# Moving the sta_lo subtractions from GpSimd to VectorE, and ordering the first loads anew

### What is the reference?

```python
h = relu(layernorm(x))
out = relu(concat([h, einsum('bid,bij->bjd', h, adj) / adj.sum(-1)[:, :, None]]) @ W.T + b)
x = x + out
h = relu(layernorm(x))
for i, (W, b) in enumerate(params):          # three layers
    h = h @ W + b
    nh = h / maximum(norm(h), 1e-12)
    h = einsum('bpq,bqc->bpc', adj * einsum('bij,bkj->bik', nh, nh), h)
    if i == 2: h = relu(h)
return x + h
```

### Which lines change?

The subtraction that makes `sta_lo` is taken out of GpSimd's list and put into VectorE's, at the same slots, behind `nrm` and ahead of `E_bn`. The slots by which the loads of adj_t are sorted change for the first two graphs: 1, 1, 7 and 11 for the four pairs of graph 0 (before: -8, -6, -4, -2), and 14, 16, 18, 20 for those of graph 1 (before: 0, 2, 4, 6). The first three adj pairs of graph 0 are sorted at -16, -14 and -12, its fourth at 2, and those of graph 1 at 4, 6, 8 and 10, before and after alike.

```diff
                     free = -99 if g < 2 else NT * plan.pos[3, g - 2] + 2 * j
-                    loads.append((max(free, NT * plan.pos[1, g] + 2 * j - 24), 2, "adjt", g, j))
+                    ready = (1, 1, 7, 11)[j] if g == 0 else NT * plan.pos[1, g] + 2 * j - (10 if g == 1 else 24)
+                    loads.append((max(free, ready), 2, "adjt", g, j))
...
                     i, n = norm_of(f, g)
                     inverse_root(2 + i, n, rnorm[plan.cos_index[f, g] % 4])
+                for f, g in plan.due("sta_lo", s):
+                    p = plan.pos[f, g]
+                    src = val[norm_of(f, g)[0]] if f else h_sb
+                    for h, ts, cols in HALVES:
+                        dve.wait_ge(sta_hi_done[h], plan.nth("sta_hi", (f, g)) + 1)
+                        nc.vector.tensor_tensor(tiles(sta_lo[p % 2][:, cols]), src[:, ts, :],
+                                                tiles(sta_hi[p % 2][:, cols]).bitcast(F32), ALU.subtract)\
+                            .then_inc(sta_lo_done[h], 1)
                 for g in plan.due("E_bn", s):
...
                 if 0 <= s + LO_AHEAD < SLOTS and not lo_on_dve(s + LO_AHEAD):
                     low_part(s + LO_AHEAD)
-                for f, g in plan.due("sta_lo", s):
-                    p = plan.pos[f, g]
-                    src = val[norm_of(f, g)[0]] if f else h_sb
-                    for h, ts, cols in HALVES:
-                        pool.wait_ge(sta_hi_done[h], plan.nth("sta_hi", (f, g)) + 1)
-                        nc.gpsimd.tensor_tensor(tiles(sta_lo[p % 2][:, cols]), src[:, ts, :],
-                                                tiles(sta_hi[p % 2][:, cols]).bitcast(F32), ALU.subtract)\
-                            .then_inc(sta_lo_done[h], 1)
```

### What did one profiled run look like?

The page is one execution under the profiler, slowest core; times in us unless marked ns, Lnnn a source line. Parts: engine busy times, 40 slices in busy tenths (PEclk is TensorE's granted clock), DMA queues, the critical chain, the costliest instruction groups (busy, mean ns, idle before and its releaser), DMA issues.

```text
span 869.0 us, 11328 instructions
## 1 busy us (share of the span) xinstructions
PE 767.5 (88%) x3712; PEld 625.1 (72%) x3712; DVE 550.3 (63%) x1092; ACT 487.6 (56%) x1081; POOL 575.2 (66%) x452
## 2 busy tenths in 40 slices
PE   4658879998899999998899999999899999999996
PEld 4546667787687778777777787777677787787775
DVE  5465545666878655575878765576787855555553
ACT  6444535475684555556667554457568454555352
POOL 1105379783656787786374878887273878877885
PEclk9889999999999999999999999999999999999998
DMA  9950200003452260001543450000443420000001
GB/s 352 409 212 1 73 0 2 1 1 127 164 170 98 97 218 2 1 1 49 194 146 122 146 196 21 1 1 1 156 184 122 146 74 1 0 1 2 1 0 49
DMA packets 34251, 76.89 MB, mean 88 GB/s; under 512 B 1296, under 2 KB 17680, under 8 KB 34192
## 3 DMA queue, kind: packets, MB, share of 16 engines
q1 hardware_dynamic: 34192, 76.16, 24.7%
HBM read 71.96 MB, written 4.19 MB: 88 GB/s over the span
## 4 chain that ended last, share of the span: by engine, by line
PE 39%; ACT 16%; POOL 16%; DVE 15%; issue 11%; DMA 2%; ACTq 0%; POOLq 0%; DVEq 0%
POOL mov_lo L736 13%; PE ysum L384 13%; PE gram L364 13%; PE stage L407 7%; DVE ew L457 7%; ACT squares L698 5%; PE ysum L393 5%; ACT mov_hi L618 3%; POOL sta_lo L748 3%; ACT val L635 3%; ACT ht_hi L686 2%; PE stage L409 2%; ACT yt L668 2%; DMA adj_sb<-in_adj 1%; DVE mov_lo L466 1%
## 5 line engine op out<-in xcount | busy, mean ns | idle before, releaser
L736 POOL TENSOR_TENSOR mov_lo<-ew,mov_hi 128x512 fp32r<-128x512 f32 x384 | 490.1, 1304 | 242.4 <-ACT mov_hi L618 215.8
L618 ACT ACTIVATE mov_hi<-ew 128x1024 fp32r<-128x1024 f32 x192 | 202.9, 1058 | 308.1 <-DVE ew L457 287.3
L457 DVE SCALAR_TENSOR_TENSOR ew<-gram,rnorm,adjt_sb 128x1024 f32<-128x1024 f32 x192 | 244.4, 1279 | 175.8 <-PE gram L364 89.5
L384 PE MATMUL ysum<-mov_hi,sta_hi 128*128 128x512 f32 x512 | 174.9, 412 | 42.6 <-ACT yt L668 28.2
L393 PE MATMUL ysum<-mov_lo,sta_hi 128*128 128x512 f32 x512 | 163.2, 399 | 23.7 <-POOL mov_lo L736 17.5
L384 PE MATMUL ysum<-mov_hi,sta_lo 128*128 128x512 f32 x512 | 165.9, 395 | 0.0
L384 PEld LDWEIGHTS ysum<-mov_hi,sta_hi 128*128 128x128 f32 x512 | 90.9, 190 | 69.3 <-issue 45.6
L393 PEld LDWEIGHTS ysum<-mov_lo,sta_hi 128*128 128x128 f32 x512 | 96.0, 188 | 57.4 <-POOL mov_lo L736 30.9
L364 PE MATMUL gram<-ht_hi,ht_lo 128*128 128x512 f32 x384 | 124.2, 395 | 1.5 <-DVE ew L457 1.5
L364 PE MATMUL gram<-ht_lo,ht_hi 128*128 128x512 f32 x384 | 124.4, 395 | 0.0
L364 PE MATMUL gram<-ht_hi 128*128 128x512 f32 x384 | 123.8, 394 | 0.0
(11 more groups left out here) (43 smaller groups left out, 616.7 us busy)
## 6 DMA issues: line engine op xcount, KB each, us to landing
adj_sb<-in_adj SPq DMA_DIRECT2D x32, 1024.0 KB, 6.2
adjt_sb<-in_adj_t SPq DMA_DIRECT2D x32, 1024.0 KB, 4.9
x_sb<-in_x SPq DMA_DIRECT2D x8, 512.0 KB, 5.4
out<-x_sb SPq DMA_DIRECT2D x8, 512.0 KB, 3.3
cst<-in_consts SPq DMA_DIRECT2D x1, 640.0 KB, 5.2
```

The lines of the kernel that those rows point to most:

```text
L384: mm = nc.tensor.matmul(ysum[:, part], sta[:, q * P:(q + 1) * P], mov_hi[:, s % RING_HI, part], start=(q == 0 and sta is hi), stop=False)
L457: nc.vector.scalar_tensor_tensor(out=ew[:, c % 2, :], in0=gram[:, c % 2, :], scalar=rnorm[plan.cos_index[f, g] % 4][:, q:q + 1], in1=adjt_ ...
L618: nc.scalar.activation(mov_hi[:, s % RING_HI, :], src, ACT.Copy).then_inc(hi_done, 1)
L736: nc.gpsimd.tensor_tensor(mov_lo[:, s % RING_LO, cols], ew[:, c % 2, cols], mov_hi[:, s % RING_HI, cols].bitcast(F32), ALU.subtract)\
```

### How long did it take before?

| | |
|---|---|
| median of 3 runs | 873.41 us (872.15 to 875.1) |
| profiled execution | 870.82 us, span 869.0 us |
| TensorE matmul busy | 767.5 us, 88% |
| VectorE busy | 550.3 us, 63% |
| ScalarE busy | 487.6 us, 56% |
| GpSimd busy | 575.2 us, 66% |
| mean granted clock of TensorE | 0.976 of full speed |

### What did the forecast say?

The prediction took the start to be bound by its loads and the later gain to be limited by TensorE's 17.5 us of waiting on GpSimd. Its sum was 873.4 - 9 - 6.5 = 858 us, range 848 to 867.

### Did it help?

The kernel needs nearly the same time, 0.31% less.

The changed kernel takes 871.31 us (median of 20 runs, 869.23 to 873.41) against 873.45 us before, a ratio of 0.9969 with a 95% interval of 0.9959 to 0.9978. The profiled execution has a span of 869.1 us; before it was 869.0 us. That execution of before was one of its quicker ones (870.82 us), so the two profiled executions differ by 0.1 us where the medians differ by 2.1.

A forecast was written before the change was run, and what follows sets the result against it.

The forecast's parts named there:

- The start: First 75 us, bound by loads: with two adj_t pairs ahead of the fourth adj pair, yt comes some 9 us earlier.
- what the ring takes back: At the start: waiting for the three-pair ring of adj tiles to be freed offsets some of 7.7 us; no separate size.
- the small steps behind it: Chain from the first yt to ew: taken as latency that moves up as a whole with yt.
- The net of moving sta_lo: Later phase boundaries: moving 64 subtractions from GpSimd to VectorE was put at a net gain of 6.5 us.
- The relief of GpSimd: 83 us of subtractions leave GpSimd; the gain is bounded by TensorE's 17.5 us of idle time before the mov_lo products.
- Each subtraction: On VectorE: about half of 1333 ns, 0.67 us for each of 64, 43 us of added work.
- the give-back: VectorE, in order, waits for ScalarE's sta_hi before the next ew, losing part of the gain; no separate size.
- The forecast's own way to the other side: Half of VectorE's added 43 us falls on the path, GpSimd's relief returns nothing: 886 us; chance of slower 0.10.

### Why was the prediction wrong?

The forecast was 858 us, in a range of 848 to 867; it was 871.31 us. The kernel became faster as forecast, but by 0.3% and not by 1.8%, and only because the one part that gained outweighs the other, which lost where a gain was forecast.

**The start: right, in part by luck.** The forecast gave the load order 9 us, because the fourth pair of adj tiles no longer stands behind five megabytes of adj_t. The three pairs taken out of its way come to 7.7 us at the queue's rate, less what the ring takes back, so the last part of the 9 us had no step behind it. The first yt (ScalarE's copy of the first finished phase) came 8.3 us earlier and the small steps behind it moved up as a whole. With the new load order alone the kernel took 862.93 us, a ratio of 0.9883, or 10.2 us: the gain lasts to the end.

**The net of moving sta_lo: wrong in sign.** This is the step that failed. The forecast took 6.5 us of gain from the move: TensorE waits less for a relieved GpSimd, and VectorE's wait gives part of it back. It took nothing off for the time that the subtractions themselves hold up VectorE's next ew. With the move alone the kernel took 878.97 us, a ratio of 1.0076, 6.6 us of loss. Its parts:

- The relief of GpSimd was judged rightly as small. TensorE's idle time on GpSimd's mov_lo fell by 6.3 us, and the first convolutions of graphs 2 to 7 got 5.2 us shorter.
- Each subtraction was costed at 0.67 us on VectorE, half of a 128x1024 one. That is its undisturbed time (685 ns in the median), but added up it was 0.76 us, because nine of the 32 pairs of subtractions took 2.20 to 2.84 us instead of 1.28.
- What was named as the give-back was VectorE's wait in order for ScalarE's sta_hi. With that wait alone put on VectorE, beside the new load order, the ratio was 0.9898 against 0.9883 with the load order alone, 1.3 us. Moving sta_lo one slot later took 18 of the 22 us of waiting away, and the kernel became slower (878.62 us, a ratio of 1.0055), with 18 pairs instead of nine slow.
- The forecast's own way to the other side, half of VectorE's 43 us of added work on the path and 886 us in all, had the right place, ahead of the next ew. It had no hold-up in it, and the measured time lies between it and the forecast.

**The main cause:** a VectorE subtraction that reads two operands from SBUF was held up while GpSimd ran its own subtraction (2.38 us for a pair instead of 1.28), and held that up in turn (3.00 us instead of 2.55). With the new load order and sta_lo still on GpSimd, sixty reductions of 128x512 were added at sta_lo's place on VectorE, one operand each and their results not used. They never took over 680 ns and left the kernel at 865.65 us (ratio 0.9929). Sixty subtractions of the same size with two operands in SBUF in their stead, which waited for no other engine either, took 1513 ns in the median and made it 901.38 us (ratio 1.0299). A wide result is not what counts: VectorE's ht_lo, as large but with one operand in PSUM, never took over 693 ns. In the changed kernel such a slow pair stands in each of the six third convolutions of graphs 0 to 5, in front of the next ew, and those phases lost 10.4 us, more than the whole lead of the start. Against the 158.6 us of the new load order alone they took 1.9 us more with the reductions, 0.9 us more with the wait alone and 8.4 us more with the two-operand subtractions.

The Trainium skill, SBUF — State Buffer, section "Who interferes with whom", says that a VectorE instruction with two SBUF inputs contends with a GpSimd instruction that reads SBUF, that this is an exclusive lock, and that on trn2 `tensor_reduce` never contends. The traces agree: 678 to 1731 ns for the subtractions, 668 to 680 ns for the reductions. The Trainium skill, Perfetto Trace Analysis, section "Optimizing Scalar/DVE Operations", warns that offloading operations between GpSimd and VectorE might not help. The runs agree: here the move alone gave a ratio of 1.0076.

The trace of before held the sign of such a hold-up. Two VectorE instructions of one short chain, both 128x8; the second reads two tiles in SBUF (view of the tile pair, kernel before; min, median and max ns):

```profile
L486 DVE RECIPROCAL rec<-pair x40: 191/203/205, 7.5 to 831.1; 128x8 f32<-128x8 f32 x40
L488 DVE SCALAR_TENSOR_TENSOR pair<-rec,var x40: 167/1017/1100, 7.8 to 831.3; 128x8 f32<-128x8 f32 x40
```

An instruction of 167 ns that takes 1017 ns in the median is waiting inside its own busy time: the 29 of the 40 that took over 0.5 us all lie on GpSimd's busy time. The forecast went by means and shares, in which this does not appear.

What stays open is how the loss divides between the added work, the wait and the hold-up where they meet. The reductions cost 0.46% over the new load order alone, hardly clear of the noise, so some of the 6.6 us may be the added work itself. No run put the wait and undisturbed work together. In the third convolutions of graphs 1, 3 and 5, where VectorE also waited 1.8 us ahead of the slow pair, the changed kernel took 27.4 to 27.5 us each, against 25.9 to 26.1 with the reductions or the wait alone and 26.6 with the two-operand subtractions: there the wait has a part together with the hold-up. And some loss has no slow pair in it: the second convolutions of graphs 3 and 5 took 1.6 and 1.5 us longer than before with pairs of 1.32 and 1.37 us, and the sums of graphs 2 to 7 were 2.5 us longer. Those sums took 124.5 us with the reductions and 125.9 us with the wait alone, beside 124.4 us with the load order alone, so the wait may have its part there.

### What carries over to other kernels?

Before a two-operand SBUF instruction is moved from GpSimd to VectorE, look at what GpSimd will still be running at its new place. Here a pair of 128x512 subtractions took 2.55 us on GpSimd and 1.28 us on VectorE while GpSimd stood still, but 2.38 us beside a running GpSimd instruction, which was delayed too. Look at minimum and median of VectorE's small two-operand instructions: a wide gap, as 167 to 1017 ns here, can show the collision in the trace of the kernel as it is. And cost two changes that come together one by one; here the new order of the loads alone gave a ratio of 0.9883, and the second part took most of it back.

### What did the runs show of the hardware?

The hold-up counts as busy time, so the view of waits does not show it: in the changed kernel the pair of subtractions at 437.12 us has 2.38 us of busy time and no idle time before it. It goes both ways, as GpSimd's mov_lo pair beside it took 3.00 us instead of 2.55. Its size was the surprise: with 60 two-operand instructions added to VectorE, for which no other engine waited, VectorE's busy time rose by 82.1 us, GpSimd's by 20.9 us (575.1 to 596.0) with no work added to it, and the kernel's time by 4.2% over the one with the new load order alone (1.0299 / 0.9883).
